# The softmax row maxima through ScalarE copies and VectorE maxima, and the causal mask as a minimum behind the exponentials, in an attention and mixture-of-experts layer on eight cores

**Profile.** How to read it: one execution, slowest core, us unless ns; L and a number is a source line. 1 busy time by engine, 2 the same in 40 slices (tenths; PEclk the granted TensorE clock), 3 DMA queues, 4 the chain that set the end, 5 groups by cost and what they waited for, 6 DMA issues and landing times.

```text
span 2399.7 us, 40698 instructions; the slowest of 8 cores (2389.5 to 2399.7 us)
## 1 busy us (share of the span) xinstructions
PE 2088.1 (87%) x15062; PEld 1169.7 (49%) x15062; DVE 1135.0 (47%) x1367; ACT 956.9 (40%) x1520; POOL 368.4 (15%) x458
## 2 busy tenths in 40 slices
PE   4983887868888888888889899999999999999977
PEld 2652443424333343333344346666666666666644
DVE  5373778787566656656653465211111111111274
ACT  1320221102777777777779452222222222222222
POOL 2010000000000100010001000133333333333140
PEclk9997998869999999999999999999999999999989
DMA  9439563428658868759669710325554552511633
GB/s 153 100 87 186 109 126 98 80 53 183 115 116 115 132 110 120 123 80 150 123 89 193 172 60 35 103 74 176 176 176 131 179 175 79 176 36 36 193 106 141
DMA packets 74268, 291.71 MB, mean 122 GB/s; under 512 B 26641, under 2 KB 26929, under 8 KB 57442
## 3 DMA queue, kind: packets, MB, share of 16 engines
q0 software_dynamic: 42720, 180.50, 39.9%
q1 hardware_dynamic: 31362, 108.62, 14.6%
HBM read 453.54 MB, written 129.50 MB: 243 GB/s over the span
## 4 chain that ended last, share of the span: by engine, by line
PE 71%; DVE 12%; issue 7%; DMA 4%; ACT 4%; POOL 0%; SPq 0%; DVEq 0%; ACTq 0%; POOLq 0%
PE pst L638 17%; PE px L617 17%; DVE mx L782 9%; PE pst L464 7%; PE py L483 7%; PE px L411 4%; PE px L423 3%; ACT att L704 3%; PE py L411 3%; PE pst L423 3%; PE pst L522 2%; DMA q_rows<-qT 2%; PE px L406 2%; PE py L406 2%; DMA v_rows<-vst 1%
## 5 line engine op out<-in xcount | busy, mean ns | idle before, releaser
L704 ACT ACTIVATE att<-pst 128x1024 bf16<-128x1024 f32 (+3 forms) x640 | 552.7, 894 | 162.1 <-PE pst L468 79.4
L756 ACT ACTIVATE hT<-px,b 128x256 bf16<-128x256 f32 x496 | 207.8, 471 | 665.5 <-PE px L617 412.9
L638 PE MATMUL pst<-wbuf,hT 128*128 128x512 bf16 x1984 | 447.3, 380 | 16.5 <-DVE xo L1122 16.4
L782 DVE TENSOR_REDUCE mx<-pst 128x2 f32<-128x1024 f32 (+3 forms) x365 | 373.0, 1068 | 176.7 <-PE pst L429 91.3
L782 DVE TENSOR_REDUCE mx<-px 128x2 f32<-128x1024 f32 (+3 forms) x275 | 289.3, 1052 | 245.6 <-PE px L423 130.0
L464 PE MATMUL pst<-qh,kh 128*128 128x512 bf16 (+3 forms) x1280 | 341.8, 349 | 41.0 <-ACT att L704 37.5
L617 PE MATMUL px<-xg,wbuf 128*128 128x256 bf16 x2944 | 325.4, 273 | 23.6 <-DVE xg L1009 23.1
L1009 DVE CAST xg<-py 128x512 bf16<-128x512 f32 x92 | 63.6, 692 | 571.6 <-PE py L597 571.6
L483 PE MATMUL py<-att,va 128*128 128x512 bf16 (+3 forms) x1280 | 330.4, 348 | 0.7 <-ACT att L704 0.7
L617 PEld LDWEIGHTS px<-xg,wbuf 128*128 128x128 bf16 x2944 | 286.3, 98 | 60.6 <-issue 27.8
L638 PEld LDWEIGHTS pst<-wbuf,hT 128*128 128x128 bf16 x1984 | 191.4, 98 | 230.0 <-issue 20.4
(11 more groups left out here) (187 smaller groups left out, 1731.4 us busy)
## 6 DMA issues: line engine op xcount, KB each, us to landing
ffn_w<-ffn_w POOLq DMA_DIRECT2D x72, 1024.0 KB, 14.8
v_rows<-vst SPq DMA_DIRECT2D x64, 256.0 KB, 8.7
va<-v_rows SPq DMA_DIRECT2D x8, 2048.0 KB, 30.2
wbuf<-ffn_w SPq DMA_DIRECT2D x16, 1024.0 KB, 6.7
y_rows<-yst SPq DMA_DIRECT2D x46, 256.0 KB
k_rows<-kT SPq DMA_DIRECT2D x8, 1024.0 KB, 12.5
kh<-k_rows SPq DMA_DIRECT2D x16, 512.0 KB, 7.7
xo<-x_own SPq DMA_DIRECT2D x16, 512.0 KB, 19.0
```

Source lines behind the costliest of these rows:

```text
L638: x = mm(pst[a][:, dc * 512:(dc + 1) * 512], hT[:, hc * 256 + a * 128:hc * 256 + (a + 1) * 128], wbuf[:, col:col + 512], start=(hc == 0), ...
L704: e.activation(att[k % 4][:, o * 1024:(o + 1) * 1024].rearrange("p (h n) -> p h n", h=2)[:, :, 0:n], X[o][:].rearrange("p (h n) -> p h n", ...
L756: x = e.activation(hT[:, hc * 256:(hc + 1) * 256], ps[hp % 2][:, o * 256:(o + 1) * 256], AF.Gelu, bias=b1[:, col:col + 1])
L782: e.reduce_max(mx[:, o:o + 2], x[:].rearrange("p (h n) -> p h n", h=2)[:, :, 0:w], axis=AX).then_inc(dve.sem, dve.step("p1", p, n))
```

**Starting point.**

- time, median of 3 runs: 2396.95 us (2396.74 to 2397.89)
- the profiled execution: its time, its span: 2401.55 us, 2399.7 us
- cores' spans: 2389.5 to 2399.7 us
- PE busy: 2088.1 us (87%)
- DVE busy: 1135.0 us (47%)
- ACT busy: 956.9 us (40%)
- mean granted TensorE clock, slowest core: 0.96

**Task.**

```python
x = L0_attn_x                                  # (4, 4096, 1024) f32
qkv = x @ W_attn + b_attn                      # 16 heads of 64
att = jnp.where(tril, (q @ k.T) * 64 ** -0.5, -inf)
y = softmax(att) @ v @ W_proj + b_proj
x = layernorm(x + y)
flat = x.reshape(-1, 1024)
w = top2(softmax(flat @ router_w + router_b))  # 8 experts
out = gelu(flat @ sw1 + sb1) @ sw2 + sb2 + sum_e w[e] * (gelu(flat @ rw1[e] + rb1[e]) @ rw2[e] + rb2[e])
x = layernorm(x + out)
```

**Change tried.** Phase one takes 472 of the 640 max units instead of 365, on three tiles (`pst` and `px`) instead of two; the projections keep two PSUM banks (`py`) instead of four. Of the units of one block of 128 queries, in phase one, those marked E are copied by ScalarE from PSUM to a bf16 tile in SBUF, those marked P are read from PSUM by VectorE in a `tensor_max` with the running maximum (the first P with the copy of the E before it). The other copies are folded in by `tensor_max` from SBUF, and one `reduce_max` for each block of queries ends it. VectorE does a waiting PSUM unit ahead of waiting copies. Six copy tiles and two running maxima lie in `gap` and in the `qh` buffers of pair 1, so the load of pair 1's K and Q (`spread(1)`) comes after the last unit of phase one. In the attention, max units are still reduced by VectorE straight from PSUM; there are 168, never two in one step, and some in step 0 of a block. The mask matmuls of the diagonal steps are gone; behind the exponential VectorE takes the minimum of the last 128 columns with a tile of 0 and 1e30, and attention weights times values wait for that. The values product of the last step of a block is spread differently over the first steps of the next.

```diff
--- before.py
+++ after.py
@@ -147,9 +147,10 @@
             rl = [sa(f"rl{i}", [128, 512], F32) for i in range(2)]
             spare = sa("spare", [128, 1024])
             msk = sa("msk", [128, 8 * 128])
-            tri_m, far = msk[:, 0:128], [msk[:, 128:256], msk[:, 256:384]]
+            far = [msk[:, 128:256], msk[:, 256:384]]
             sel = msk[:, 384:512]
             low, high = [msk[:, 512 + i * 128:640 + i * 128] for i in range(2)], [msk[:, 768 + i * 128:896 + i * 128] for i in range(2)]
+            keeps = [spare[:, i * 128:(i + 1) * 128] for i in range(3)]
             mstat = sa("mstat", [128, 512])
             mx = sa("mx", [128, 64], F32)
             mxs = sa("mxs", [128, NP * NG * 8], F32)
@@ -274,11 +275,11 @@
             units = []
             for g in (range(NG) if p else reversed(range(NG))):
                 for sl in range(4):
-                    for side in range(2):
-                        for ci in range(4 - g):
+                    for ci in range(4 - g):
+                        for side in range(2):
                             lo = side * TC + (4 * g + sl) * 128 + ci * 512
                             n = min(512, (side + 1) * TC - lo)
-                            units.append((g, sl, side * (4 - g) + ci, side, ci, lo, n))
+                            units.append((g, sl, 2 * ci + side, side, ci, lo, n))
             return units
         units_of = [max_units(p) for p in range(NP)]
@@ -298,7 +299,7 @@
-            order, done, credit = [], 0, 0
+            order, done, credit, end = [], 0, 0, 5 * 80 + 32 + 24 + 16
             for x, unit in enumerate(projections):
                 while unit[1] >= 4 and maxima[done][1] <= unit[1] - 4:
                     order.append(maxima[done])
@@ -306,17 +307,19 @@
                 if x == len(projections) - 12:
                     order.append(("nm", 0, 0))
                 order.append(unit)
-                credit = min(credit + 9, 12)
-                while credit >= 4 and projections.index(needs(*maxima[done][1:])) < x:
+                credit = min(credit + 3, 4)
+                while credit >= 1 and done < end and projections.index(needs(*maxima[done][1:])) < x:
                     order.append(maxima[done])
                     done += 1
-                    credit -= 4
+                    credit -= 1
+            while done < end:
+                order.append(maxima[done])
+                done += 1
             return order, done
         first, early = phase_one()
         def beside():
             rows_at = {(0, 5): (0, 1), (1, 5): (0, 2), (2, 4): (0, 3), (2, 6): (1, 0)}
@@ -325,11 +328,7 @@
                 q, m = rows_at.get((g, i), (0, 0))
                 if (g, i) in rows_at and p + q < NP:
                     table[k][1].append(("nm", p + q, m))
-                elif i and done < len(maxima):
-                    table[k][1].append(maxima[done])
-                    done += 1
-                if (g, i) in ((0, 7), (0, 9), (0, 11), (0, 12), (1, 7), (1, 8)) and done < len(maxima):
-                    table[k][0].append(table[k][1].pop())
+                elif i < 13 - 4 * g and done < len(maxima):
                     table[k][1].append(maxima[done])
                     done += 1
                 if (p, g, i) == (NP - 1, 2, 6):
@@ -337,15 +336,55 @@
             assert done == len(maxima)
             return table
+        KINDS = {8: "EPEPEEPE", 6: "EPEEPE", 4: "EPEP", 2: "EP"}
+        def through_act(p, n):
+            g, place = units_of[p][n][0], units_of[p][n][2]
+            return KINDS[8 - 2 * g][place] == "E"
+        def vector_order():
+            order, held = [], []
+            for what, p, n in first:
+                if what == "nm":
+                    order += held + [("nm", p, n)]
+                    held = []
+                if what == "p1":
+                    g, sl, place = units_of[p][n][:3]
+                    if not through_act(p, n):
+                        order += [("banks", p, n)] + held
+                        held = []
+                    elif place:
+                        held.append(("copy", p, n))
+                    if place == 7 - 2 * g:
+                        held.append(("slot", p, g, sl))
+            return order + held
+        vector_first = vector_order()
+        taken = [("p1", p, n) for what, p, n in first if what == "p1" and through_act(p, n)]
+        ev = ([gap[:, i * 1024:(i + 1) * 1024] for i in range(4)]
+              + [qh[1][0][:, i * 1024:(i + 1) * 1024] for i in range(2)])
+        top = [qh[1][1][:, i * 1024:(i + 1) * 1024] for i in range(2)]
+        def by_head(ap, w):
+            return ap.rearrange("p (h n) -> p h n", h=2)[:, :, 0:w]
         units_at = beside()
         rows = [("nm", 0, 0)] + [u for halves in units_at for h in halves for u in h if u[0] == "nm"]
-        def attend_at(k):
-            if k > 1 and steps[k - 1][2] == 0:
+        def attend_at(k, o):
+            i = steps[k][2]
+            if k == 0 or (i, o) == (1, 0):
                 return []
-            return [k - 2, k - 1] if k > 2 and steps[k - 2][2] == 0 else [k - 1] if k else []
+            if i in (1, 2):
+                first = k - i
+                return {(1, 1): [(first, 0)], (2, 0): [(first, 1), (first + 1, 0)],
+                        (2, 1): [(first + 1, 1)]}[(i, o)]
+            return [(k - 1, o)]
         SH0 = [("s", i) for i in range(4)]
         EX = [("x", i) for i in range(NBLK)]
@@ -365,7 +404,8 @@
         def rank3(ap, n):
             return ap.rearrange("p (t e) -> p t e", e=n)
-        SINGLE = [4, 5, 6, 7]
+        SINGLE = [6, 7]
+        known = [-1]
         uses, owner, slot_of = [0] * 5, [None] * 8, {}
         v_first = {}
         for what, p, c in projections:
@@ -415,9 +455,12 @@
             def max_unit(p, n, ring):
                 g, sl, place, side, ci, lo, w = units_of[p][n]
                 s0 = (4 * g + sl) * 128
-                if n == 0 or needs(p, n) != needs(p, n - 1):
+                made = projections.index(needs(p, n))
+                if made > known[0]:
                     e.wait_ge(act.sem, act.at(*needs(p, n)))
-                x = X[slot(("p1", p, n), (dve, ("p1", p, n)), ring)]
+                    known[0] = made
+                reader = (act, ("ev", p, n)) if len(ring) > 1 and through_act(p, n) else (dve, ("p1", p, n))
+                x = X[slot(("p1", p, n), reader, ring)]
                 half = lambda t, h: t[h * 64:(h + 1) * 64]
                 for h in range(2):
                     i = mm(x[:, h * 512:h * 512 + w], half(qT[p % 4], h)[:, s0:s0 + 128],
@@ -462,17 +505,16 @@
                 lo = o * TC + j * 128
                 for h in range(2):
                     m = mm(x[:, h * 512:h * 512 + n], kh[p % 2][h][:, lo:lo + 128],
-                           qh[p % 2][h][:, q0:q0 + n], start=True, stop=not diagonal(g, i))
-                if diagonal(g, i):
-                    for h in range(2):
-                        m = mm(x[:, h * 512 + n - 128:h * 512 + n], far[j % 2] if o else tri_m, identb[:],
-                               start=False, stop=True)
+                           qh[p % 2][h][:, q0:q0 + n], start=True, stop=True)
                 m.then_inc(pe.sem, pe.step("qk", p, g, i, o))
             def attend(k, o):
                 p, g, i = steps[k]
                 n, j = width(g, i), 15 - i
-                e.wait_ge(act.sem, act.at("exp", p, g, i, o))
+                if diagonal(g, i):
+                    e.wait_ge(dve.sem, dve.at("seen", p, g, i, o))
+                else:
+                    e.wait_ge(act.sem, act.at("exp", p, g, i, o))
                 if i == 0 and o == 0:
                     if g == 0:
                         e.wait_ge(d_va[p % 2].sem, d_va[p % 2].at(p))
@@ -489,17 +531,17 @@
             e.wait_ge(d_msk.sem, d_msk.at("all"))
             for what, p, n in first:
                 if what == "p1":
-                    max_unit(p, n, [0, 1])
+                    max_unit(p, n, [0, 1, 2])
                 elif what == "nm":
-                    nm_unit(p, n, [0, 1])
+                    nm_unit(p, n, [0, 1, 2])
                 else:
                     project(what, p, n)
             e.wait_ge(act.sem, act.at(*projections[-1]))
             for k, (p, g, i) in enumerate(steps):
                 for o in range(2):
                     score(p, g, i, o)
-                    for u in attend_at(k):
-                        attend(u, o)
+                    for u in attend_at(k, o):
+                        attend(*u)
                     for what, q, n in units_at[k][o]:
                         if what == "p1":
                             max_unit(q, n, [2])
@@ -678,6 +720,16 @@
                                      bias=ball[:, col:col + 1])
                 i.then_inc(act.sem, act.step(what, p, c))
+            def take(p, n):
+                x, w, r = X[slot_of[("p1", p, n)]], units_of[p][n][6], taken.index(("p1", p, n))
```

(77 more changed lines are left out.)

**Estimate beforehand.** It took phase one as bound mostly by VectorE and the attention as nearly balanced between ScalarE and TensorE; -10 us and -45 us sum to -55 us, giving 2343 us, between 2300 and 2390.

**Outcome.** Faster: a run takes 2.7% less time than it did.

The changed kernel takes 2332.6 us (2331.1 and 2334.0) against 2397.4 us before: a ratio of 0.9728, 95% interval 0.9704 to 0.9751. (Some executions of a program on all cores are slowed on one die; every number here leaves those out.) The profiled execution took 2331.1 us, its slowest core 2330.1 us.

What follows compares the result with a forecast made beforehand.

Steps and rivals of the forecast that it cites:

- Phase one 10 us shorter, with 107 more units: Phase one: VectorE's units cost 25 us more, against a third tile, ScalarE's copies and a higher clock; net 10 us shorter.
- short waits: Phase one: VectorE's idle time is short waits for the next unit's scores, with two tiles in turn; no size given.
- A higher clock: Phase one: a busier TensorE brings a higher granted clock, one offset to VectorE's 25 us more; no size of its own.
- The rate of the bf16 maxima: Phase one, VectorE: a maximum of bf16 copies takes an estimated 0.68 us, half of the columns' time.
- The rival of 2420 us: bf16 maxima run at 1.22 us, phase one grows 60 to 80 us, attention gives back 45; slower had chance 0.12.
- The 107 units take 0.27 us each off TensorE, 29 us: Attention: TensorE loses 107 units of about 0.27 us, 29 us of its work, not all on the path.
- The mask matmuls gone, 27 us gained: Attention: TensorE loses 512 mask matmuls of 53 ns, 27 us of its work, not all on the path.
- a link behind each diagonal exponential: Attention: the minimum adds this wait, one reason to take 45 us of the 56 us; no size of its own.
- -10 and -45: Phase one 10 us shorter and the attention 45 us shorter, together -55 us, with the experts' stage unchanged.

**Why the total came out right and two of its terms did not.**

The prediction was 2343 us and the kernel took 2332.6 us. The total was right, partly by luck: its errors cancelled, and a cause it gave no price was at work.

- **What set the result.** The measured gain of 65 us comes from phase one, which now takes 107 more max units in no more time, so that the attention has that many less; no single part is all of it. Done alone on the kernel before, the third PSUM tile for the max units (with two PSUM banks instead of four for the projections) gave 36 us (2361 against 2397), and the later load of the second pair's K and Q 19 us (2378). With all 472 units of phase one reduced by VectorE alone, two tiles instead of three cost 84 us (2437 against 2353): this is the largest part. The ScalarE copies gave 21 us (2353 without them, 2333 with them). The minimum took back 17 us alone (2417 against 2400 of the kernel before in the same series) and 27 us in the change (2306 with the mask matmuls back). How the parts add was not measured, nor the new order of the units or of the values products by itself.
- **"Phase one 10 us shorter, with 107 more units": right in number, in part by luck.** It was 2 us shorter on the slowest core, 15 and 22 on two others, 13 in the mean of the eight. The prediction read the stage as bound mostly by VectorE's work, and its idle time as short waits. VectorE's work came out as forecast (412 us for 472 units against 415). But the wait between tiles was the larger part: with the third tile alone, and the same 365 units at the same rate, the first exponential came 39 us earlier, while the 63 us of work that the ScalarE copies took off VectorE (455.2 to 392.1 us between 60 and 600 us) gave 12 us on the slowest core and 21 in the mean. VectorE stood idle 148 of those 540 us with the copies and 85 without. The prediction named the tile, but gave it no number.
- **"A higher clock": yes where the projections run, and no in the mean.** From 60 to 512 us the granted clock was 0.94 against 0.88 before. From 512 to 598 us, max units without projections, it was 0.54, almost all of it at the lower of the two levels, with TensorE busy 46.7 of 86 us behind VectorE; over 60 to 600 us both kernels have 0.88.
- **The rate of the bf16 maxima: right.** A maximum of bf16 copies took 692 ns against the 0.68 us put down, a read of PSUM 1219 ns. The rival of 2420 us said 1.22 us for both, and phase one 60 to 80 us longer through it. Its rate was wrong, and so was what it made of it: with every unit read from PSUM by VectorE at 1.22 us the kernel still took only 2353 us. The closing reduction stayed at 1216 ns although its source is bf16. The Trainium skill, page "VectorE: DVE Perf Modes", section "The perf-mode tier table (the rule you actually need)", has `tensor_tensor` at twice the rate for bf16 in SBUF and `tensor_reduce` at the single rate for every type; both agree with this trace.
- **"The 107 units take 0.27 us each off TensorE, 29 us": a third of what it was.** Moving 96 of the units back beside the attention cost it 90 us (778 against 688), 0.93 us each. The step that failed is to price a unit by TensorE's own work. (Its row, 64.1 us for 164 units, gives 0.39 us; what was taken off for latency rests on no row. With 0.39 the term would have been 42 us.) A unit also holds `px`, the one PSUM tile left for it in the attention, until VectorE has reduced it: 2.1 us a turn for 512 keys, 1.55 us for 384. The scores stand behind the next unit in TensorE's program and wait with it. One unit in a full step of about 2.1 us is nearly free (0.14 us in the mean). A second one makes the step 3.4 to 3.7 us long, two turns, and costs 1.4 us; the kernel before has six such steps in a pair of heads (3.2 to 3.7 us), the change none. The rest, mostly units in narrow diagonal steps, came to 4.5 us a pair. Letting VectorE read half of each unit, with TensorE's work unchanged, took 7.1 of the 13.1 us a pair back.
- **But moving them paid little by itself.** The 90 us were bought with 82 us of phase one: with 96 units moved back the kernel takes 2339.5 us. In phase one these units run when the projections are over, at about 0.85 us each, with VectorE busy 78.4 of 86 us.
- **"The mask matmuls gone, 27 us gained": the wrong sign.** What the 128-column matmuls cost by themselves was not measured; the first two blocks of a pair take 58.2 us with them and 57.8 us with the minimum, so that there the exchange is worth 0.4 us. The minimum put 73 us of work on VectorE's queue, between the exponentials and the small writes that TensorE waits for. The prediction named a link behind each diagonal exponential, and TensorE did wait 12.7 us in all for minima; the larger cost was at the two diagonal steps in a pair where the negated maxima are laid into the rows of `qh`, the tile of the queries. Moving only those two to steps without a mask gave 24 of the 27 us back (2308.5 us against 2332.6), with every minimum kept; that the same move would have helped with the mask matmuls too was not tried.
- **Missed: the stall of the transfers.** The kernel before had 35 us, from 210 to 245, in which TensorE worked 4 us and VectorE not at all. It was in the trace, as one wait of ScalarE of 39.6 us for a buffer of values: the store that frees it stood in the transfer queue behind the load of the second pair's K and Q, which waited for that pair's own stores to land. The diff moves this load, as a side effect of where the copies are kept; the prediction gave the line no price. Moved alone, it brought the first exponential 27 us forward and the kernel to 2378 us.
- **The sum.** -10 and -45 were forecast, -2 and -64 measured on the slowest core, with -4 in the rest. In the attention, the gain from the units was put at a third of its size and the mask's 27 us had the wrong sign; the two errors nearly met. That is luck: with the masks left as matmuls the kernel takes 2306 us, 37 us below the forecast. One of its inputs was off without bearing on this: ScalarE's operations on the sums take 40 us in the kernel before, not 32.

**What to carry to other kernels.**

Price a piece of work that several engines hand over by the turn of the buffer it holds, set against the length of the step that it stands in, and not by the busy time of one engine: a max unit cost 0.14 us as the only one in a wide step and 1.4 us as the second. When an engine is busy for 69% of a stage, ask of its idle time whether one more buffer would fill it, before taking work off it. Before moving work off an engine, look at what stands behind it in the queue that takes it: a minimum of 0.3 us cost most where a small write for TensorE stood behind it. And read every line of a diff that changes the order of a transfer queue against the longest single waits of the trace.

**What the runs showed of the hardware that was not expected.**

A reduction over 1024 bf16 elements in SBUF took 1216 ns, as long as over 1024 f32 elements in PSUM (1219 ns), so that copying to bf16 helps only in the maxima (692 ns). ScalarE's copy of the same size to bf16 took 1.02 to 1.03 us. The granted clock of TensorE was 0.54 for the 86 us in which it only fed VectorE, busy for half of the time; the two matmuls of a full max unit showed 0.61 us there against 0.39 us at the full clock in the attention.
